# Padded TensorE operands, three fill matmuls before the last wait of four stages per batch, and another stage order

## What was changed

Operands with 33 or 97 rows (`ik`, `qk_w`, `SR`, `R`, `g_sb`, `qk_parts`, `k_sb`, `prod`) become 128 rows high, with zeros in the added rows, and the matmuls of `tokens`, `qk`, `norms`, `sim` and `tokens2` contract over all 128. In `norms`, `sim`, `union` and `px` the wait for the stage's own input moves last, and three matmuls of fp16 ones (128x128 by 512 columns, into the bank that the stage then overwrites) stand in front of it. The running count moves from PE to DVE (`mrow`, `msum`), with one bf16 matmul more in `rank`. `tokens2` of the last batch writes other banks and has other waits. The warm block before the expert phase has 20 matmuls instead of 24, and it and `turn_x(0)` stand ahead of the wait for the tables. `ORDER` is another order of the same stages.

```diff
-WARM = 24
+WARM = 20
 CODE = 64
-CONSTS = 18
+CONSTS = 32
 WARM_SETUP = 8
+WARM_STAGE = 3
...
 ORDER = """
+smooth_a.0 tokens.0 copy_s.0 var.0 rho.0 qk_high.0 kappa.0 qk_split.0 gram.0 copy_gram.0 gram_rest.0
+gram_mid.0 gram_low.0 turn.0 shift_w.0 tokens.1 smooth_b.0 qk.0 high_w.0 copy_s.1 copy_turn.0 copy_k.0 var.1
...
+scatter.6 norm2.7 top2.7 exp_logits.7 rank.7 shares.7 place.7 scatter.7
...
-        ik = sb("ik", [KA, 2 * KA])
-        qk_w = sb("qk_w", [KA, 2 * HD])
+        ik = sb("ik", [128, 2 * KA])
+        qk_w = sb("qk_w", [128, 2 * HD])
...
-        SR = sb("SR", [KS, B, T])
-        R = sb("R", [KS, 2, NC2])
+        SR = sb("SR", [128, B, T])
+        R = sb("R", [128, 2, NC2])
...
-        g_sb = sb("g_sb", [KS, 2, 2, KA], BF16)
+        g_sb = sb("g_sb", [128, 2, 2, KA], BF16)
         g_rest = sb("g_rest", [KA, 2, KA])
         g_mid = sb("g_mid", [KA, 2, KA], BF16)
-        qk_parts = sb("qk_parts", [KS, 3, 2 * HD], BF16)
-        k_sb = sb("k_sb", [KA, 2, HD])
-        prod = sb("prod", [KA, 2, 2 * HD])
+        qk_parts = sb("qk_parts", [128, 3, 2 * HD], BF16)
+        k_sb = sb("k_sb", [128, 2, HD])
+        prod = sb("prod", [128, 2, 2 * HD])
...
-        counts = sb("counts", [1, B, NP])
+        msum = sb("msum", [TOK, B + 1, NP], BF16)
+        mrow = sb("mrow", [TOK, NP])
...
-        TOK2 = ps_tok2[0:TOK, :, 0:3 * NC2].rearrange("p a (j n) -> p a j n", n=NC2)
+        tok2 = [(ps_qk if b == B - 1 else ps_tok2)[0:TOK, :, 0:3 * NC2].rearrange("p a (j n) -> p a j n", n=NC2)
+                for b in range(B)]
...
+            const(pool.memset(SR[64:128, 0, :], 0.0))
             const(pool.memset(lift[:, 0:1], UP_TOKEN / 2 * LN2))
             const(pool.memset(lift[:, 1:2], UP_HEAD / 2 * LN2))
-            const(pool.memset(g_sb[32:64, :, :, :], 0.0))
-            const(pool.memset(qk_parts[32:64, :, :], 0.0))
-            const(pool.memset(R[32:64, :, :], 0.0))
-            const(pool.memset(SR[32:64, 1:3, :], 1.0))
-            const(pool.memset(attn[:, :, :, :], 0.0))
-            const(pool.memset(SR[32:64, 3:5, :], 1.0))
-            const(pool.memset(SR[32:64, 5:8, :], 1.0))
+            const(pool.memset(g_sb[:, :, :, :], 0.0))
+            const(pool.memset(qk_parts[:, :, :], 0.0))
+            const(pool.memset(R[:, :, :], 0.0))
+            const(pool.memset(prod[:, :, :], 0.0))
+            for b in range(1, B):
+                const(pool.memset(SR[32:64, b, :], 1.0))
+                const(pool.memset(SR[64:128, b, :], 0.0))
+                if b == 2:
+                    const(pool.memset(attn[:, :, :, :], 0.0))
             const(pool.memset(onesb[:, :], 1.0))
+            const(pool.memset(msum[:, 0, :], 0.0))
...
+            for area in (ik[:, :], qk_w[:, :], k_sb[:, :, :]):
+                step(dve, dve.memset(area, 0.0))
...
+                dve.wait_ge(done["top2"], b + 1)
+                dve.tensor_reduce(mrow[:, :], mask[:, b % 2].rearrange("p j e -> p e j"), AX, ALU.add)
                 dve.wait_ge(chosen_ready, b + 1)
                 dve.tensor_tensor(chosen[:, b % 2], chosen[:, b % 2], exl[:, b % 2], ALU.mult)
                 step(dve, dve.reciprocal(sums[:, 1, :], sums[:, 0, :]))
+                dve.tensor_tensor(msum[:, b + 1, :], mrow[:, :], msum[:, b, :], ALU.add).then_inc(counted, 1)
...
-                dve.tensor_copy(counts[:, b, :], RUNNING).then_inc(counted, 1)
...
-            def fill(n):
+            def fill(n, bank=ps_tok2[:, 1, :]):
 
                 for _ in range(n):
-                    pe.matmul(ps_tok2[:, 1, :].rearrange("p (a k) -> p a k", a=4), lhsT=ones16[:, :],
+                    pe.matmul(bank.rearrange("p (a k) -> p a k", a=4), lhsT=ones16[:, :],
                               rhs=ones16[:, :].rearrange("p (a k) -> p a k", a=1).to_broadcast((128, 4, 128)), start=True, stop=True)
...
+                if b:
+                    pe.wait_ge(consts, 2 * b + 9 + (b > 2))
                 for j in range(NT):
-                    last = pe.matmul(TOKS[:, j, :], lhsT=SR[0:KA, b, TOK * j:TOK * j + TOK], rhs=ik[:, :],
+                    last = pe.matmul(TOKS[:, j, :], lhsT=SR[:, b, TOK * j:TOK * j + TOK], rhs=ik[:, :],
...
             def norms(b):
-                pe.wait_ge(done["prods"], 2 * b + 2)
                 if b >= 1:
                     pe.wait_ge(done["clamp"], b)
+                fill(WARM_STAGE, ps_norm[:, :])
+                pe.wait_ge(done["prods"], 2 * b + 2)
                 for p in range(HP):
-                    pe.matmul(NQ[:, p:p + 1], lhsT=prod[:, b % 2, 128 * p:128 * p + 128], rhs=ones[0:KA, 0:1],
+                    pe.matmul(NQ[:, p:p + 1], lhsT=prod[:, b % 2, 128 * p:128 * p + 128], rhs=ones[:, 0:1],
                               start=True, stop=True)
                 kp = prod[:, b % 2, HD:2 * HD].rearrange("k (p i e) -> k i p e", i=2, e=DH)
                 for i in range(2):
-                    last = pe.matmul(NK[64 * i:64 * i + 64, :], lhsT=ones[0:KA, 0:64], rhs=kp[:, i], start=True, stop=True)
+                    last = pe.matmul(NK[64 * i:64 * i + 64, :], lhsT=ones[:, 0:64], rhs=kp[:, i], start=True, stop=True)
                 last.then_inc(done["norms"], 1)
 
             def sim(b):
-                pe.wait_ge(done["copy_k"], b + 1)
                 if b >= 1:
                     pe.wait_ge(sim_read, b)
+                fill(WARM_STAGE, ps_sim[:, :])
+                pe.wait_ge(done["copy_k"], b + 1)
                 for h in range(H):
                     i, p = h % 2, h // 2
                     last = pe.matmul(SIM[64 * i:64 * i + 64, DH * p:DH * p + DH], lhsT=qk_w[:, DH * h:DH * h + DH],
...
                 last.then_inc(done["sim"], 1)
 
             def union(b):
-                pe.wait_ge(done["probs"], 2 * b + 2)
                 pe.wait_ge(done["prods"], 2 * emitted_before("union", b, "prods"))
+                pe.wait_ge(done["copy_k"], emitted_before("union", b, "qk"))
                 if b >= 1:
                     pe.wait_ge(done["copy_u"], b)
+                fill(WARM_STAGE, ps_qk[:, 0, :])
+                pe.wait_ge(done["probs"], 2 * b + 2)
                 for p in range(HP):
                     last = pe.matmul(UNION[p // 3][:, p % 3, :], lhsT=attn[:, b % 2, p, :], rhs=wc_out[:, p, :],
                                      start=True, stop=True)
...
                     pe.wait_ge(rank_read, n)
 
             def px(b):
+                bank_small("px", b)
+                if b == 0:
+                    pe.wait_ge(setup_sb, 12)
+                fill(WARM_STAGE, ps_small[:, :])
                 pe.wait_ge(done["copy_u"], b + 1)
-                bank_small("px", b)
                 for p in range(HP):
                     last = pe.matmul(PX, lhsT=vT[:, p, :], rhs=u_sb[:, b % 2, p, :], start=(p == 0), stop=(p == HP - 1))
                 last.then_inc(done["px"], 1)
...
             def tokens2(b):
                 pe.wait_ge(done["copy_px"], b + 1)
                 pe.wait_ge(done["copy_turn"], emitted_before("tokens2", b, "turn"))
-                if b >= 1:
+                if b == B - 1:
+                    pe.wait_ge(done["copy_u"], B)
+                    pe.wait_ge(done["prods"], 2 * B)
+                elif b >= 1:
                     pe.wait_ge(done["norm2"], b)
                     pe.wait_ge(done["square"], b)
                     pe.wait_ge(done["copy_c"], b)
                 for j in range(NT):
-                    last = pe.matmul(TOK2[:, j // 3, j % 3, :], lhsT=SR[:, b, TOK * j:TOK * j + TOK], rhs=R[:, b % 2, :],
+                    last = pe.matmul(tok2[b][:, j // 3, j % 3, :], lhsT=SR[:, b, TOK * j:TOK * j + TOK], rhs=R[:, b % 2, :],
                                      start=True, stop=True)
                 last.then_inc(done["tokens2"], 1)
 
...
                 bank_small("rank", b)
                 if b == 0:
                     pe.wait_ge(table_consts, TABLE_CONSTS)
-                for j in range(NT):
-                    pe.matmul(RUNNING, lhsT=onesb[0:TOK, 0:1], rhs=mask[:, b % 2, j, :], start=(j == 0),
-                              stop=(b == 0 and j == NT - 1))
-                if b:
-                    pe.matmul(RUNNING, lhsT=ones[0:1, 0:1], rhs=counts[:, b - 1, :], start=False, stop=True)
                 pe.matmul(RANK, lhsT=tri[0:TOK, 0:TOK], rhs=mask[:, b % 2], start=True, stop=False)
-                if b:
-                    pe.matmul(RANK, lhsT=ones[0:1, 0:TOK],
-                              rhs=counts[:, b - 1:b, :].to_broadcast((1, NT, NP)), start=False, stop=False)
                 for j in range(NT - 1):
                     pe.matmul(RANK[:, j + 1:NT, :], lhsT=onesb[0:TOK, 0:TOK],
                               rhs=mask[:, b % 2, j:j + 1, :].to_broadcast((TOK, NT - 1 - j, NP)), start=False, stop=False)
                 pe.matmul(RANK, lhsT=step_row[:, 0:TOK],
                           rhs=pair_base[:, :].rearrange("p (j e) -> p j e", j=1).to_broadcast((1, NT, NP)),
```

(90 more changed lines are left out.)

## The computation

```python
# x (8, 32, 750) fp32; D = 128, 8 heads of 64, 8 experts with F = 512, top 2
xt = transpose(x, (0, 2, 1)); x_diff = difference along time, first row 0
x_emb = x_diff @ W_ve.T + b_ve
h = ((ewma(x_emb) + flip(ewma(flip(x_emb)))) * 0.5) @ W_lin.T + b_lin       # alpha 0.1

n = layernorm(h); xn = l2norm(n) * sqrt(128) * gamma
q, k, v = split(xn @ w_qkv)                  # each (8, heads, 64, 750)
q, k = l2norm over time(q) * exp(temperature), l2norm over time(k)
attn = softmax((q @ k.T) * 8)                # 64 x 64 for each head
h = h + (attn @ v) @ w_out

xf = layernorm(h); probs = softmax(xf @ Wr + br); top 2 experts for each token
h = h + sum over the chosen e of probs_e * (relu(xf @ W1[e] + b1[e]) @ W2[e] + b2[e])
```

## The kernel as it stood

| | before |
|---|---|
| time, median of 3 runs | 396.02 us (393.74 to 401.97) |
| time of the profiled execution | 395.8 us |
| its span in the profile | 394.1 us |
| mean granted TensorE clock | 0.83 |
| PE busy | 335.6 us (85%) |
| PEld busy | 279.6 us (71%) |
| DVE busy | 273.1 us (69%) |
| ACT busy | 210.3 us (53%) |
| POOL busy | 180.9 us (46%) |
| share of the chain that ended last | PE 66%, DVE 18%, ACT 6%, issue 5% |

### One profiled run, no edit

How to read it: one execution, slowest core, us unless ns; L and a number is a source line. 1 busy time by engine, 2 the same in 40 slices (tenths; PEclk the granted TensorE clock), 3 DMA queues, 4 the chain that set the end, 5 groups by cost and what they waited for, 6 DMA issues and landing times.

```text
span 394.1 us, 11137 instructions
## 1 busy us (share of the span) xinstructions
PE 335.6 (85%) x3550; PEld 279.6 (71%) x3550; DVE 273.1 (69%) x846; ACT 210.3 (53%) x599; POOL 180.9 (46%) x205
## 2 busy tenths in 40 slices
PE   6579999996998997323899999999999999999980
PEld 2348687774886775211499999999988888888970
DVE  6864569988987876476378787887665656565650
ACT  2462767765869743300598788798433333333420
POOL 8820003107477786475777775000067275620230
PEclk9955566867769855555999999999999999999996
DMA  6413007062111111014244445222244444433300
GB/s 192 138 39 109 2 22 193 2 169 54 39 37 48 47 44 44 22 44 137 84 137 145 158 141 156 88 82 109 90 162 160 155 163 164 162 136 135 124 23 12
DMA packets 26563, 39.10 MB, mean 99 GB/s; under 512 B 7046, under 2 KB 12022, under 8 KB 26508
## 3 DMA queue, kind: packets, MB, share of 16 engines
q1 hardware_dynamic: 19660, 28.57, 21.8%
q0 software_dynamic: 6848, 9.81, 9.4%
HBM read 11.57 MB, written 6.41 MB: 46 GB/s over the span
## 4 chain that ended last, share of the span: by engine, by line
PE 66%; DVE 18%; ACT 6%; issue 5%; DVEq 1%; DMA 1%; POOLq 0%; SPq 0%; ACTq 0%
PE ps_qk L1511 4%; PE ps_tok L1511 4%; PE ps_qk L1512 3%; PE ps_tok L1512 3%; PE ps_sim L1531 3%; PE ps_sim L1530 3%; PE ps_qk L1513 3%; PE ps_sim L1532 3%; PE ps_tok L1513 3%; DVE wg_sb L1191 3%; PE ps_norm L1531 3%; PE ps_tok L1406 3%; PE ps_qk L1378 3%; PE ps_norm L1530 3%; PE ps_norm L1532 3%
## 5 line engine op out<-in xcount | busy, mean ns | idle before, releaser
L625 POOL DMA_INDIRECT out<-row x47 | 46.2, 984 | 96.2 <-DVE row L1221 55.4
L591 POOL DMA_INDIRECT rows<-row,pos x48 | 60.0, 1250 | 25.8 <-issue 15.7
L843 ACT ACTIVATE wqkv_sb<-ps_tok 128x512 f16<-128x512 f32 x60 | 35.6, 597 | 43.6 <-PE ps_tok L1513 43.5
L843 ACT ACTIVATE wqkv_sb<-ps_qk 128x512 f16<-128x512 f32 x61 | 36.2, 597 | 35.1 <-PE ps_qk L1513 34.4
L602 POOL DMA_INDIRECT row<-rows,gidx x47 | 44.8, 952 | 17.2 <-issue 13.6
L1191 DVE SCALAR_TENSOR_TENSOR wg_sb<-ps_tok,wqkv_sb 128x512 f16<-128x512 f32 x60 | 39.3, 688 | 16.5 <-ACT wqkv_sb L843 10.3
L1191 DVE SCALAR_TENSOR_TENSOR wg_sb<-ps_qk,wqkv_sb 128x512 f16<-128x512 f32 x61 | 40.0, 687 | 13.6 <-ACT wqkv_sb L843 6.7
L1530 PE MATMUL ps_norm<-w2h,wqkv_sb 128*128 x244 | 44.5, 219 | 0.7 <-DVE wg_sb L1191 0.7
L1532 PE MATMUL ps_norm<-w2h,wg_sb 128*128 x244 | 44.4, 219 | 0.0
L1531 PE MATMUL ps_norm<-w2l,wqkv_sb 128*128 x244 | 44.4, 219 | 0.0
L1531 PE MATMUL ps_sim<-w2l,wqkv_sb 128*128 x240 | 43.7, 219 | 0.0
(11 more groups left out here) (291 smaller groups left out, 918.9 us busy)
## 6 DMA issues: line engine op xcount, KB each, us to landing
wraw<-w1s SPq DMA_DIRECT2D x75, 256.0 KB
wraw<-in_L_ffn_W SPq DMA_DIRECT2D x8, 256.0 KB, 3.9
wraw<-in_L_ffn_W SPq DMA_DIRECT2D x4, 512.0 KB, 7.6
w1row<-in_L_ffn_W SPq DMA_DIRECT2D x4, 512.0 KB, 9.6
wqkv_sb<-in_L_attn_w_qkv SPq DMA_DIRECT2D x1, 768.0 KB, 5.3
rows<-row,pos POOLq DMA_INDIRECT x48, 3.4
row<-rows,gidx POOLq DMA_INDIRECT x47
out<-row POOLq DMA_INDIRECT x47
```

The costliest lines, as they stand in the source:

```text
L591: pool.indirect_dma_start(rows, bass.IndirectOffsetOnAxis(ap=pos[:, b, j:j + 1], axis=0), row[0:TOK, NT * b + j, :], None).then_inc(sent, 16)
L625: pool.indirect_dma_start(out_rows, bass.IndirectOffsetOnAxis(ap=row[0:n, t, DEST:DEST + 1].bitcast(U32), axis=0), row[0:n, t, 0:D], None, ...
L843: act.activation(hhi[:, u % 3, at], HPS[u % 2][:, at], ACT.Relu).then_inc(h_high, 1)
```

## A guess before measuring

The prediction took the batch phase to be bound by TensorE at a reduced clock. It summed 396.0 - 4 - 5 - 2 - 1 - 2 = 382, kept 3.5 us back and forecast 385.5 us, range 373 to 408.

## Measured

The edit saved 3.0% of the run time.

| | before | after |
|---|---|---|
| time, median | 396.44 us (393.74 to 401.97, 4 runs) | 383.16 us (382.27 to 386.64, 4 runs) |
| ratio, 95% interval | | 0.9695 (0.9641 to 0.9749) |
| span of the profiled execution | 394.1 us | 381.8 us |
| mean granted TensorE clock | 0.83 | 0.924 |
| PE / DVE busy | 335.6 / 273.1 us | 321.4 / 276.2 us |

The kernel became 3.05% faster.

A forecast was written before the change was run, and what follows sets the result against it.

The forecast's parts named there:

- What bounds the kernel: PE at a reduced clock: Batch phase from about 20 us: TensorE-bound, busy 94.0 of 100 us at clock 0.72 between 40 and 140 us.
- The clock rises to about 0.9 in the batch phase: Between 40 and 140 us: fills with padding supposed to lift the clock to 0.9, making 67.7 us at full clock 75.2.
- 20 to 40 us at half clock give back 5 us: From 20 to 40 us: 17.5 us of PE work at clock 0.50 gives back about 5 us.
- the batches behind them on balance 4: From 40 to 140 us: 75.2 us plus 20 for fills less about 5 for counts is 90.2, minus 4 us.
- token stages in the tail 1: In the tail: token stages such as the one of 3.05 us at half clock lose about 1 us.
- The fills cost 84 x 0.24 = 20 us: Batch phase: 84 filler matmuls at an estimated 0.24 us each at clock 0.9 add 20 us of PE time.
- 3.5 us back for stages that VectorE ends: Whole kernel: 3.5 us withheld from the summed gain, moving 382 to a forecast of 385.5 us.
- Counts off PE 5 us: Batch phase: most running-count matmuls leave PE, saving about 5 us.
- rank in the tail 2 us: In the tail: rank loses about 0.8 us in each of two or three batches, minus 2 us.
- warm block 2 us: Before the experts: 20 matmuls instead of 24 and no wait for the tables, minus 2 us.
- The strongest way to the other side: Fills too short to lift the clock lengthen PE's queue by 28 us, ending near 415 us; slower by over 2%: 0.21.
- The added memsets hide behind the first loads: At the kernel's start: the added memsets should mostly hide behind the first loads; no time was charged.

## Looking back

### Why the prediction came out, and which of its steps did not

The forecast was 385.5 us (373 to 408) and the measured time 383.16 us. The main cause of the measured gain is the rows of zeros in the TensorE operands. With them alone put into the old kernel, it took 385.88 us at a ratio of 0.9752; with everything else of the change, fills included, but contractions over 33 and 97 rows, the ratio was 0.9965. The zero rows add no time to a matmul, and with them the granted clock from 40 to 140 us is higher: 0.81 against 0.72 in the old kernel, 0.96 against 0.86 in the changed one.

- **What bounds the kernel: PE at a reduced clock. Right for the kernel before.** Between 40 and 140 us PE was busy for 94.0 of 100 us at a clock of 0.72, and it had about 65 us of that stretch of the chain that ended last. After the change the clock was 0.96 and PE had 33 us of that chain, VectorE 44.
- **The clock rises to about 0.9 in the batch phase. Right in direction and nearly in size (0.96); wrong in the cause.** The prediction said that padding adds rows and not columns, charged nothing for it, which was right, and let the fills do the lifting with it. Taking the fills out left 383.1 us at a clock of 0.86; taking the contraction over all rows out left 396.14 us, also at 0.86. The fills raise the clock, but use the PE time that they win; the zeros raise it and use none.
- **20 to 40 us at half clock give back 5 us, the batches behind them on balance 4, token stages in the tail 1. About right.** The second token stage of the first batch began at 50.96 instead of 57.69 us (6.7 us), the way from there to the same stage of the last batch shortened by 2.2 us, and that last stage, at full clock now, by 1.6 (3.05 to 1.45). These are differences of two profiled executions.
- **The fills cost 84 x 0.24 = 20 us of a phase that PE bounds. This is the step that failed.** They measured 0.30 us each, 28.8 us in all, and cost far less than 20 us: 383.16 us with them, 383.1 without. The ratios to the kernel before are 0.9695 and 0.9601, each on its own runs, and their intervals overlap; so the fills may cost nothing or up to some 2%, which is 8 us, and which of the two stays open. Once the zeros had raised the clock, PE was no longer what ended the phase: without fills it was busy for 79.5 of 100 us and VectorE for 88.9, the chain had VectorE for 58 us and PE for 27, and PE waited for 19.7 us. With the fills it waited for 9.9. The prediction kept only 3.5 us back for stages that VectorE ends. That the total came out is luck: 20 us for the fills that were not paid nearly cancelled 18.8 us for the clock (94.0 to 75.2 us) that VectorE let through only in part. The same sum without the fills gives about 365 us; the kernel without them took 383.1.
- **Counts off PE 5 us, rank in the tail 2 us, warm block 2 us. Mis-sized together.** The kernel with all of these, but with neither fills nor the padded contraction, had a ratio of 0.9962 (0.9918 to 1.0007), so at most 0.8% or 3 us, where 9 were forecast. In its profiled execution the last token stage ended where it did before (159.79 against 159.84 us), so the 5 us for the counts did not appear; the way from there to the first expert matmul took 30.8 instead of 33.1 us, 2.3 of the 4 us for rank and warm block. Between the last token stage and the first expert matmul the chain shortened by 1.9 us in the changed kernel, although the warm block of 7.09 us left the chain altogether: the scatters and the gather of rows end that stretch now. With the clock raised, the rest of the change may be worth more: padding alone gives 0.9752 (0.9685 to 0.982), padding with the rest but no fills 0.9601 (0.9512 to 0.969); these intervals just touch, on two chips, and the question stays open.
- **The strongest way to the other side: fills too short to lift the clock, ending near 415 us. It did not happen.** The fills raised the clock even with operands of 33 and 97 rows (0.86 against 0.72), and the time stayed the same there (0.9965). A neighbour of it is real: the changed kernel with fills of one row took 403.14 us in the shortest of its four runs. So the fills' 128 rows seem to matter to what they do to the clock.
- **The added memsets hide behind the first loads. Nearly.** The first token stage of the second batch began at 23.05 instead of 22.16 us.

The time that PE is busy does not by itself set the clock. From 20 to 40 us the kernel before had PE busy for 17.5 of 20 us at a clock of 0.50; with the padding alone it had 15.7 of 20 us, less, at 0.70.

The Trainium skill, page "TensorE: Matmul & The Clock Gate", section "What's actually happening", says that the clock gate is set by how busy the engine has been recently. Read as occupied time, that does not agree with this case's rows: 94% of 100 us occupied at 0.72, and 0.81 at 87% once the same matmuls contracted over 128 rows. The measurement decides, and it says that the rows taking part count too.

The same page says in the section "Why this matters for your kernels": "K=32 single mm = same time as K=128". This case's trace agrees. The key norm, 256 fp32 columns, with 33 rows in the kernel before (minimum, median and maximum ns):

```profile
L1359 PE MATMUL ps_norm<-prod,ones x32: 376/515/686, 38.8 to 135.9; 33*64 33x256 f32 x32
```

and with 128 rows in the kernel after:

```profile
L1371 PE MATMUL ps_norm<-prod,ones x32: 378/430/687, 35.0 to 127.6; 128*64 128x256 f32 x32
```

The fastest, 376 and 378 ns, and the slowest, 686 and 687 ns, are the same. The median fell from 515 to 430 ns, but not by the rows: it was 427 ns with 33 rows in the kernel with the new order and neither fills nor the padded contraction.

### What to carry to other kernels

Where PE is nearly always busy and the granted clock is still low (here 94.0 of 100 us at 0.72), look at how many rows the matmuls contract over: zeros up to 128 rows cost only memsets and memory, and gave 2.5% here by themselves. Try that before filler matmuls, whose clock gain is paid for in PE time (0.9965 with fills and few rows). And once a faster clock takes PE off the critical path, make the sum on the engine that is next, here VectorE with 89 of 100 us busy.

### What the runs showed of the hardware that was not expected

- Rows of zeros count. The added rows hold nothing but zeros, no value changes, and the clock of 20 to 40 us went from 0.50 to 0.70, that of 40 to 140 us from 0.72 to 0.81, in the kernel where they were the only change.
- Matmuls of one row seem to work against the clock: 0.877 over the span with them, 0.895 without them and 0.924 with 128-row ones (one execution with one-row fills, the shortest of four).
- Clock and time part company: 0.86 from 40 to 140 us went with 383.1 us without fills and with 396.14 us with fills and few rows; 0.96 with the fills brought no time over 0.86 without them (383.16 against 383.1 us).
